# Feed-forward stage: row maxima, scale chain, scale spread and rounding placed elsewhere in the periods, the last block rounded two slices a period, the result copied tile by tile

**Profile.** How to read it: one execution, slowest core, us unless ns; L and a number is a source line. 1 busy time by engine, 2 the same in 40 slices (tenths; PEclk the granted TensorE clock), 3 DMA queues, 4 the chain that set the end, 5 groups by cost and what they waited for, 6 DMA issues and landing times. The chain is left out here.

```text
span 2696.8 us, 46170 instructions; the slowest of 8 cores (2685.0 to 2696.8 us)
## 1 busy us (share of the span) xinstructions
PE 2327.1 (86%) x14630; PEld 1043.1 (39%) x14630; DVE 1824.1 (68%) x2605; ACT 1776.2 (66%) x1812; POOL 611.1 (23%) x553
## 2 busy tenths in 40 slices
PE   4998888888775979999789899999987787999986
PEld 2443333333233434444334344444432343444432
DVE  4667777777587777887757355555546867777773
ACT  1198888888846755556221899999995676555531
POOL 1100001333355002243541000000003600232345
PEclk9999999999888989999999999999999898999998
DMA  7643333454633311121355100000012431111112
GB/s 158 111 140 130 123 126 127 147 143 139 198 117 126 118 48 55 63 76 66 96 162 105 26 14 16 17 17 17 17 48 79 141 133 47 56 63 71 64 62 78
DMA packets 76611, 238.81 MB, mean 89 GB/s; under 512 B 8032, under 2 KB 16352, under 8 KB 76128
## 3 DMA queue, kind: packets, MB, share of 16 engines
q0 software_dynamic: 41696, 126.36, 16.4%
q1 hardware_dynamic: 34688, 109.51, 11.9%
HBM read 210.94 MB, written 42.21 MB: 94 GB/s over the span
## 5 line engine op out<-in xcount | busy, mean ns | idle before, releaser
L760 ACT ACTIVATE s_pt<-psc,s_bnd 128x1024 bf16<-128x1024 f32 x1024 | 1065.0, 1120 | 137.1 <-PE psa L467 83.9
L467 PE MATMUL psa<-s_pt,s_vsb 64*128 64x512 bf16 (+1 forms) x4056 | 669.3, 387 | 63.5 <-DVE s_ivfm L665 62.0
L1171 PE MATMUL psc<-s_w2q,s_gact 128*128 128x512 fp8e4 x2048 | 457.9, 383 | 23.1 <-POOL s_gact L1427 14.0
L448 PE MATMUL psc<-s_qk 64*128 64x512 bf16 x2048 | 414.5, 385 | 62.9 <-ACT s_pt L760 53.7
L1382 ACT ACTIVATE s_gact<-s_hb,cb_sb,cw_sb 128x512 bf16<-128x512 bf16 x256 | 187.5, 803 | 304.7 <-DVE s_hb L1234 304.7
L387 PE MATMUL psb<-s_xn,s_xqfm 64*128 64x512 bf16 x1744 | 348.9, 379 | 12.0 <-DVE s_bnd L627 11.7
L1427 POOL CAST s_gact<-s_yi 128x1024 bf16<-128x1024 int16 x128 | 181.1, 1442 | 677.6 <-DVE s_yi L1298 677.5
L467 PEld LDWEIGHTS psa<-s_pt,s_vsb 64*128 64x128 bf16 (+1 forms) x4056 | 198.6, 100 | 289.9 <-issue 241.4
L1171 PEld LDWEIGHTS psc<-s_w2q,s_gact 128*128 128x128 bf16 x2048 | 201.7, 99 | 271.2 <-issue 36.8
L1136 PE MATMUL psa<-s_xqfm,s_w1g 128*128 128x512 bf16 x1024 | 244.5, 391 | 19.7 <-DVE s_sgb L1290 10.7
L590 DVE RECIPROCAL s_ivfm<-s_ivfm 128x512 f32<-128x512 f32 x64 | 214.2, 3346 | 41.7 <-DMA s_ivfm<-sums 41.7
(11 more groups left out here) (128 smaller groups left out, 2767.7 us busy)
## 6 DMA issues: line engine op xcount, KB each, us to landing
s_wst<-w_t POOLq DMA_DIRECT2D x64, 1024.0 KB, 6.0
s_w1g<-w1q SPq DMA_DIRECT2D x64, 512.0 KB, 3.2
s_wst<-x SPq DMA_DIRECT2D x32, 512.0 KB, 4.1
s_ivfm<-sums SPq DMA_DIRECT2D x128, 128.0 KB, 2.9
s_xb<-x SPq DMA_DIRECT2D x32, 512.0 KB, 3.9
x2scr<-s_xb SPq DMA_DIRECT2D x32, 512.0 KB, 2.6
s_x2b<-x2scr POOLq DMA_DIRECT2D x16, 1024.0 KB, 5.2
out<-s_x2b POOLq DMA_DIRECT2D x32, 512.0 KB, 3.8
```

What stands on the lines that cost most here:

```text
L448: ins = t_.matmul(scp[t % 2][:, h * 512:(h + 1) * 512], kbuf(p)[r, kt * 128:kt * 128 + 128], qbuf(p)[r, qb * 512:qb * 512 + 512], start=Tr ...
L467: ins = t_.matmul(acc[0:out, h * 512:(h + 1) * 512], vsb[rows, v1:v2], exps(t)[rows, h * 512:(h + 1) * 512], start=(kt == 0 and r == 0), s ...
L760: a.activation(exps(t), scp[t % 2][:], AF.Exp, bias=small(p, 13)).then_inc(ex)
L1171: ins = t.matmul(fps[:, f0:f0 + 512], gact[:, g0:g0 + 128], w2q[:, c * D + nb * 512:c * D + (nb + 1) * 512], start=(c == 0), stop=(c == HC ...
```

**Timings so far.**

| what | value |
|---|---|
| time, median of 3 runs | 2697.45 us (2697.42 to 2902.57) |
| profiled execution: its time / its span | 2698.32 us / 2696.8 us |
| busy share of the span: TensorE, VectorE, ScalarE, GpSimd | 86%, 68%, 66%, 23% |
| second sequence's feed-forward stage, from first matmul to the end | 2171.67 to 2696.8 us |
| 16 matmuls of `hidden` (L1136) where nothing disturbs them | 3.62 us |
| 32 matmuls of `second` (L1171), one slice, where nothing disturbs them | 7.07 us |
| first sequence's stage, waits of TensorE: for the folded maxima, GpSimd's cast, the spread scale's copy, ScalarE's copy, VectorE's evacuation before the spread, the scale chain | 12.0, 8.3, 5.4, 4.6, 4.5, 4.1 us |
| last matmul of `second` ends / end of the span | 2676.7 / 2696.8 us |

**Task.**

```
def act_quant(x):
    scale = 127.0 / clip(max(abs(x), axis=-1, keepdims=True), 1e-05)
    return clip(round(x * scale), -128, 127) / scale
...
h = bit_linear(x, w1)                  # 1024 -> 4096, both sides quantised
h = depthwise_conv1d(h, w, b)          # 3 taps along the rows, one filter per hidden column
h = silu(h)
f = bit_linear(h, w2)                  # 4096 -> 1024: quantises h by the maximum of each row
x = x + layernorm(f)
```

**Change tried.** The operations stay the same; their places in the engines' lists change. Row maxima of the first three blocks are folded earlier within the period: in period 9 after the evacuation, in periods 17 and 25 (and 33) ahead of it. The first block's scale chain stands in period 9 instead of 10, and its spread copy right behind the first addition of period 10. TensorE spreads the scales of the two middle blocks behind `second` instead of ahead of it, and transposes the last block's maxima between the two halves of slice 22. Rounding stands ahead of the evacuation in most periods; slices 25 to 31 are rounded two a period in periods 35 to 38. `copy_f` copies each half of the result when that half is done, and `second` waits for each half by itself; the semaphore `slice_done` counts halves, so the waits of the next sequence's loads and projections go from 24, 32 and 8 to 48, 64 and 16 (not shown).

```diff
@@ -1047,6 +1047,12 @@
     def am_n(P):
         return 2 * (P + 1) - (P // 8 + 1)
 
+    def rounded_at(P):
+
+        if P < 35:
+            return [P - 10] if P >= 10 else []
+        return [W for W in (2 * P - 45, 2 * P - 44) if W < NW]
+
     with contextlib.ExitStack() as es:
         w2q = ctx.place(s, "w2q", [128, HC * D], F8)
         hb = ctx.place(s, "hb", [128, 2 * 4 * 514], BF16)
@@ -1160,10 +1166,10 @@
                 if W == 0:
                     t.wait_ge(w2_in, 16)
                     t.wait_ge(halo, 8)
-                if kk == 0 and W >= 4:
-                    t.wait_ge(cpd, W // 4)
                 t.wait_ge(cst, 2 * W + 2)
                 for j in range(2):
+                    if kk == 0 and W >= 4:
+                        t.wait_ge(cpd, W // 2 - 1 + j)
                     for c in range(8 * kk, 8 * kk + 8):
                         g0 = ((b + 1) % 2) * HC * 512 + c * 512 + pr * 256 + j * 128
                         for nb in range(2):
@@ -1171,7 +1177,9 @@
                             ins = t.matmul(fps[:, f0:f0 + 512], gact[:, g0:g0 + 128],
                                            w2q[:, c * D + nb * 512:c * D + (nb + 1) * 512],
                                            start=(c == 0), stop=(c == HC - 1))
-                ins.then_inc(sl)
+                    ins.then_inc(sl)
+                    if W == 22 and j == 0:
+                        max_rows(3)
 
             def max_rows(b):
                 t.wait_ge(fold, 2 * b + 2)
@@ -1184,11 +1192,13 @@
             for P in range(NP + LAG):
                 if P < NP:
                     hidden(P)
-                if P % 8 == 2 and 10 <= P < NP + 8:
+                if P == 10 or P == 34:
                     spread((P - 10) // 8)
                 if P >= LAG:
                     second(P - LAG)
-                if P % 8 == 1 and 9 <= P < NP + 8:
+                if P == 18 or P == 26:
+                    spread((P - 10) // 8)
+                if P % 8 == 1 and 9 <= P < NP:
                     max_rows((P - 9) // 8)
             if after:
                 after.tensor(t)
@@ -1301,7 +1311,7 @@
 
             def stats(q):
                 b, lo = q // 2, 2 * (q % 2)
-                v.wait_ge(cpd, q + 1)
+                v.wait_ge(cpd, 2 * q + 2)
                 if q >= 1:
                     v.wait_ge(ab, 2 * q)
                 for j in range(2):
@@ -1330,28 +1340,44 @@
             v.memset(hal[:], 0.0).then_inc(ivs)
             v.wait_ge(ivs, 1)
             for P in range(NP + LAG + 2):
-                if P % 8 == 2 and 10 <= P < NP + 8:
+                if P % 8 == 2 and 18 <= P < NP + 8:
                     scale_chain((P - 10) // 8)
+                if P == 34:
+                    spread_copy(3)
                 if P >= 16 and P % 4 == 0:
                     affine((P - 16) // 4)
+                if P % 8 == 1 and 17 <= P < NP + 8:
+                    absolute(P - 2)
+                    maximum(P - 2)
+                    fold_max((P - 9) // 8)
+                if P % 8 != 2 or P == 34:
+                    for W in rounded_at(P):
+                        quantise(W)
                 if P < NP:
                     evacuate(P)
+                if P == 9:
+                    absolute(7)
+                    maximum(7)
+                    fold_max(0)
                 if 1 <= P <= NP:
                     add_right(P - 1)
-                if 2 <= P <= NP + 1:
+                if P == 9:
+                    scale_chain(0)
+                if P == 10:
+                    spread_copy(0)
+                if 2 <= P <= NP + 1 and P % 8 != 1:
                     absolute(P - 2)
                 if 1 <= P <= NP:
                     add_left(P - 1)
                 if P < NP:
                     left_products(P)
-                if 2 <= P <= NP + 1:
+                if 2 <= P <= NP + 1 and P % 8 != 1:
                     maximum(P - 2)
-                if P % 8 == 1 and 9 <= P < NP + 8:
-                    fold_max((P - 9) // 8)
-                if P % 8 == 2 and 10 <= P < NP + 8:
+                if P == 18 or P == 26:
                     spread_copy((P - 10) // 8)
-                if 10 <= P < 10 + NW:
-                    quantise(P - 10)
+                if P % 8 == 2 and 10 <= P < NP:
+                    for W in rounded_at(P):
+                        quantise(W)
                 if P >= 15 and P % 4 == 3 and (P - 15) // 4 < NQ:
                     stats((P - 15) // 4)
                 if after and P == NP + 6:
@@ -1367,16 +1393,18 @@
         @blk.scalar
         def _(a):
             def copy_f(q):
-                a.wait_ge(sl, 4 * q + 4)
                 if q >= 1:
                     a.wait_ge(fin, 2 * q)
-                a.activation(fsb[:], fps[:], AF.Copy).then_inc(cpd)
+                for j in range(2):
+                    a.wait_ge(sl, 8 * q + 7 + j)
+                    a.activation(fsb[:, j * D:(j + 1) * D], fps[:, j * D:(j + 1) * D],
+                                 AF.Copy).then_inc(cpd)
 
             def products(P):
                 b, g = P // 8, P % 8
                 a.wait_ge(edge, P + 1)
                 if b >= 2:
-                    a.wait_ge(sl, 8 * (b - 2) + 4 + g // 2 + 1)
+                    a.wait_ge(sl, 2 * (8 * (b - 2) + 4 + g // 2 + 1))
                 for c in range(4):
                     cc = 4 * g + c
                     a.activation(gchunk(P, c), hrow(P, c, 1), AF.Identity,
@@ -1450,8 +1478,8 @@
                     g.dma_start(rows(dr["out"], q, j), x2b[:, j * D:(j + 1) * D]).then_inc(out_st, 16)
 
             for P in range(NP + LAG + 3):
-                if 10 <= P < 10 + NW:
-                    cast(P - 10)
+                for W in rounded_at(P):
+                    cast(W)
                 if P >= 14 and P % 4 == 2 and (P - 14) // 4 < NQ:
                     load_x2((P - 14) // 4)
                 if P >= 15 and P % 4 == 3 and (P - 15) // 4 < NQ:
```

**Effect.** The kernel now needs 0.85% less time.

The kernel after the change takes 0.9915 of the time before, with a 95% interval of 0.9892 to 0.9937. Its undisturbed runs took 2671.44, 2675.68 and 2677.57 us, those before 2697.42 to 2698.81 us: about 22 us are won, where 52 were forecast. (In some runs of either kernel the cores of one die run at a lower granted clock and the time is longer; medians over all runs hold these, the ratios leave them out.)

What follows compares the result with a forecast made beforehand. TensorE was taken to bound the stage, so only its waits and slowed matmuls could be won: 7, 6, 11 and 1 us make 25 a stage, 50 in two, plus perhaps 2: 52 us, hence 2645 us, range 2630 to 2664.

Steps and rivals of the forecast that it cites:

- TensorE bounds the stage and only its waits can be won: Where the change acts: TensorE runs without gaps except at block meetings and last slices; 36.3 us of waits, second sequence's stage.
- First block, 7 us a stage: First block's hand-over: earlier fold saves some 3 us, earlier spread copy about 2.5, less slowed matmuls 1.5; 7 us.
- The two middle blocks, 6 us a stage: Middle blocks: 12.0 less 8.7, and 4.5 us of waits vanish; hidden then waits about 1 us each; 6 us.
- Last block, 11 us a stage: Last block: 14.4 us of waits go, the fold stops slice 22 about 4 us, some slow matmuls regained; 11 us.
- Two equal stages, 25 us each: Both sequences' stages: each gains 25 us, 50 in two, with perhaps 2 more from slow matmuls.
- Last copy, 1 us: End of a stage: the last copy of the result ends on a half, gaining 1 us.
- The way to a slower time, evacuation behind rounding: Some 21 periods a stage: TensorE waits 1.7 us each for banks, 70 us lost, 2715 us; thought unlikely.

**Why the prediction was wrong.**

The forecast was 2645 us, and the change gave 0.9915 of the time before, about 2675 us. The direction and the place of the gain were right, the size was about twice too large. The main cause: the gain at the hand-overs between blocks lasts, but the 7.6 us that the last block wins in the second sequence's stage are given back behind slice 24 (8.0 us), and nearly so in the first one's, because rounding two slices a period puts four casts instead of two ahead of a residual addition in GpSimd's list.

- **TensorE bounds the stage and only its waits can be won.** Right. No engine's busy time got shorter; TensorE's stayed the same (2327.1 and 2326.8 us).
- **First block, 7 us a stage.** Right: 6.66 us by the timeline, in part by luck. The forecast counted 5.5 us of waits, by the operations that the fold and the spread copy pass, and 1.5 us for slowed matmuls. The waits for the folded maxima and for the spread copy went from 8.7 to 5.4 us and from 5.4 to 2.4 us, 6.3 us together, and the 16 matmuls behind them from 5.90 to 5.30 us, only 0.6.
- **The two middle blocks, 6 us a stage.** Too much: 4.16 us. The forecast took the waits of before away and saw only the spread copy come back (1.0 us a block, right). It did not see that the reduction of the maxima came late: TensorE waits 1.7 and 1.8 us for it in the two blocks. By the traces the early rounding brings GpSimd's cast and residual addition forward too, and VectorE's operations ahead of the reduction are slowed beside them. With the moves of the first three blocks alone, and rounding left where it was, this wait is absent and the middle blocks give 7.7 us (289.25 to 281.54).
- **Last block, 11 us a stage.** This is the step that failed, and in it the claim that ScalarE's copy would no longer hold TensorE up. The forecast took the 14.4 us of waits for GpSimd, the scale chain and ScalarE's copy as gone, against about 4 us for a new stop at the fold. Measured, the scale chain's 4.1 us went and the new stop is 2.4 us, but 3.2 of the 5.7 us for GpSimd stayed and the copy's 4.6 became 7.4: 13.0 us of waits in all. Up to slice 24 the block gave 7.64 us, near the 8.7 that the forecast leaves for that part (11 less the second wait of 2.3 us for the copy). But slice 28 then waited 7.42 us for the copy instead of 2.28, and ran 2.84 us slower behind the wait. The copy by halves shortens the copy itself; it cannot begin before GpSimd has added the previous rows' residual from the same buffer, and that addition stood behind four casts, where it had stood behind two. The forecast never asked what ScalarE's copy itself waits for. Two runs show it from two sides: with one slice a period and the rest of the change kept, slices 24 to 31 ran without a stop in the second stage and the kernel took 2660.3 us (ratio 0.9852), and with two slices a period but the addition ahead of two of the casts they also ran without a stop (ratio 0.9874 against 0.9915). Two slices a period alone, in the kernel before, made it slightly slower (1.0029, from 1.0000 to 1.0058): there the wait grew from 2.28 to 4.12 us only, because TensorE came to slice 28 later.
- **Two equal stages, 25 us each.** Only partly right. In the first sequence's stage the delay cost less than it looks: with the addition moved, both tails got over 10 us shorter, 21 us in all, but the next attention then waited 14.7 us instead of 6.0 for VectorE, and 11 us came back by the ratios. With one slice a period the tails got 10.5 and 3.5 us shorter, and 17 us came back by the ratios (15 by the times). That run is still 15 us above the forecast: the first stage's tail stays 7 us longer than the second's, and the middle blocks are as after the change.
- **Last copy, 1 us.** Right: from the last matmul to the end it is 18.9 instead of 20.1 us.
- **The way to a slower time, evacuation behind rounding.** It did not come about: in the middle of the blocks `hidden` and `second` run without a gap. What early rounding did cost lies at the hand-overs, in the 3.5 us above.

How the gain divides is shown by the hand-overs of the first three blocks alone: 0.9890 (0.9873 to 0.9907), against 0.9915 (0.9892 to 0.9937) for the whole change. What the rest of the change does to the middle and the last block comes to nothing or a small loss, by these intervals. Where in the attention the first stage's gain is taken back, and why the reduction in the middle blocks is late, was read from the traces and not tried.

**What to carry to other kernels.**

When a wait is removed, follow the buffer one step further: ask what the releaser itself waits for, and go through the list of that engine in order, because an engine that is busy a quarter of the time can still hold the end if a short addition stands behind four casts. Work done early on an in-order engine is early only for its own consumer and late for everything behind it. It also brings forward the work that it releases on other engines, so look at what that will run beside.

**What the runs showed of the hardware.**

A stop can cost more than its length. These are windows of the kernel after the change, the eight slices of the second stage's tail: us, busy us of TensorE, its weight loads, VectorE, ScalarE and GpSimd with the number of instructions, the granted clock, the DMA share and GB/s.

```profile
2591.30:2619.10 27.80, 27.78 (x128) 12.43 (x128) 21.36 (x23) 3.25 (x3) 18.90 (x15) 1.00 0.12 38
2619.10:2626.50 7.40, 0.00 (x1) 0.03 (x2) 3.88 (x2) 1.17 (x2) 7.38 (x5) 0.70 0.03 13
2626.50:2657.10 30.60, 30.60 (x128) 13.05 (x128) 3.43 (x10) 4.16 (x4) 9.68 (x9) 0.91 0.37 135
```

Through the wait of 7.4 us the granted clock falls to a mean of 0.70 and in the 128 matmuls behind it the mean is 0.91, that is, part of them ran at 1.2 GHz and not at 2.4: the first 14 took 5.60 us at a clock of 0.50, and all of them 30.63 us instead of 27.79. Before the change, the wait of 2.28 us at the same place left the clock at 1.00 and the matmuls at 27.79 us. With two slices a period in the kernel before, the wait of 4.12 us lay between: the clock was 1.00 in it but 0.94 behind it, and the matmuls took 29.47 us.

VectorE and GpSimd slow each other. Two rounding operations take 2.35 us alone and 5.23 us when the first falls on a cast of GpSimd (1.95 us) and the second on its residual addition (3.35 us); the two additions take 4.64 us alone and 6.58 us there:

```profile
2617.75 5.23 DVE L1308 TENSOR_TENSOR s_yi<-s_gact,s_sgb 128x1024 int16<-128x1024 bf16 x2 [1.00 <-POOL s_gact L1455]
...
2664.75 4.64 POOL L1474 TENSOR_TENSOR s_x2b<-s_x2b,s_fsb 128x1024 f32<-128x1024 f32 x2 [2.08 <-ACT s_fsb L1429]
```

The Trainium skill, "GPSIMD Engine Reference", section 1 (Specifications), says that GpSimd's interfaces to SBUF are shared with VectorE, with contention when VectorE has two inputs in SBUF. The trace agrees: rounding reads two tiles of SBUF, and 5.23 us stand against 2.35.
